# The low half of the attention probabilities, subtracted on GpSimd in place of VectorE

**Profile.** The page is one execution under the profiler, slowest core; times in us unless marked ns, Lnnn a source line. Parts: engine busy times, 40 slices in busy tenths (PEclk is TensorE's granted clock), DMA queues, the critical chain, the costliest instruction groups (busy, mean ns, idle before and its releaser), DMA issues.

```text
span 577.3 us, 15324 instructions
## 1 busy us (share of the span) xinstructions
PE 500.6 (87%) x5666; PEld 381.0 (66%) x5666; DVE 469.2 (81%) x1258; ACT 386.0 (67%) x779; POOL 94.2 (16%) x111
## 2 busy tenths in 40 slices
PE   3577789898998987999898989789898998989976
PEld 2455567676776765668676767567676776767653
DVE  6869698998889887698989889498998988798721
ACT  3666476868667675766768686376868766675722
POOL 7110110202020210202002020020202020110110
PEclk9798789999899989889998999789999998999989
DMA  7110000102010100101010010100101000000000
GB/s 155 30 57 1 19 20 28 31 2 57 2 48 9 39 19 23 40 2 37 22 37 19 3 55 3 41 20 21 37 2 56 3 20 2 20 1 20 2 18 19
DMA packets 34068, 15.03 MB, mean 26 GB/s; under 512 B 7956, under 2 KB 33856, under 8 KB 33984
## 3 DMA queue, kind: packets, MB, share of 16 engines
q1 hardware_dynamic: 31728, 13.61, 8.8%
q10 hardware_dynamic: 2256, 0.33, 0.4%
HBM read 9.74 MB, written 4.19 MB: 24 GB/s over the span
## 4 chain that ended last, share of the span: by engine, by line
PE 50%; DVE 19%; ACT 14%; issue 12%; POOL 3%; DMA 1%; ACTq 0%; DVEq 0%; POOLq 0%; SPq 0%
PE bank_e L1163 9%; ACT kh L482 7%; PE bank_d L1117 6%; PE o_ps L1101 5%; PE bank_d L1143 4%; PE st_ps L1082 4%; DVE kl L733 4%; ACT x2n L441 3%; PE bank_b L1062 3%; PE bank_c L1143 2%; POOL rstd L369 2%; PE bank_c L1132 2%; PE bank_a L1062 2%; DVE st L647 2%; PE st_ps L1085 2%
## 5 line engine op out<-in xcount | busy, mean ns | idle before, releaser
L508 ACT ACTIVATE ph<-st_ps 128x512 f16<-128x512 f32 x128 | 76.7, 600 | 74.6 <-PE st_ps L1085 74.6
L369 POOL TENSOR_TENSOR rstd<-var,half_power 128x4 f32<-128x4 f32 x32 | 38.2, 1193 | 444.9 <-DVE var L664 444.9
L761 DVE TENSOR_TENSOR pl<-pf,ph 128x512 f16<-128x512 f32 x128 | 86.7, 687 | 2.3 <-ACT pf L509 1.9
L509 ACT ACTIVATE pf<-st_ps 128x512 f32<-128x512 f32 x128 | 77.3, 604 | 0.0
L1082 PE MATMUL st_ps<-qm,kh 128*128 128x256 f16 x256 | 74.2, 290 | 0.3
L1085 PE MATMUL st_ps<-mT,pick 128*128 128x128 bf16 x512 | 74.0, 228 | 0.0
L1082 PE MATMUL st_ps<-qm,kl 128*128 128x256 f16 x256 | 73.9, 289 | 0.0
L1101 PE MATMUL o_ps<-vh,ph 128*128 128x34 f16 x512 | 58.4, 179 | 4.2 <-DVE pl L761 3.3
L1163 PE MATMUL bank_e<-wot,hid 128*128 128x128 f32 x512 | 60.7, 277 | 0.8 <-ACT hid L531 0.8
L1101 PEld LDWEIGHTS o_ps<-vh,ph 128*128 128x128 f16 x512 | 49.2, 96 | 16.8 <-issue 10.8
L1163 PEld LDWEIGHTS bank_e<-wot,hid 128*128 128x128 f32 x512 | 58.4, 192 | 1.9 <-ACT hid L531 1.5
(11 more groups left out here) (134 smaller groups left out, 1227.4 us busy)
## 6 DMA issues: line engine op xcount, KB each, us to landing
xt<-in_x SPq DMA_DIRECT2D x16, 256.0 KB, 2.9
ct<-in_ctx SPq DMA_DIRECT2D x16, 256.0 KB, 3.7
out<-ot SPq DMA_DIRECT2D x16, 256.0 KB, 2.5
wirows<-in_L_ffn_wi_W SPq DMA_DIRECT2D x1, 256.0 KB
worows<-in_L_ffn_wo_W SPq DMA_DIRECT2D x1, 256.0 KB
wq<-in_L_xattn_Wq ACTq DMA_DIRECT2D x2, 64.0 KB
wk<-in_L_xattn_Wkv ACTq DMA_DIRECT2D x2, 64.0 KB
perm<-in_wo_rows SPq DMA_DIRECT2D x1, 128.0 KB
```

The lines of the kernel that those rows point to most:

```text
L369: pool.tensor_tensor(to[:, :], var[:, :], half_power[:, :], ALU.pow).then_inc(done, 1)
L508: act.activation(ph[:, u % RING, :], st_ps[u % 2][:, :], ACT.Exp, scale=SCALE).then_inc(ph_ready, 1)
L509: act.activation(pf[:, u % RING, :], st_ps[u % 2][:, :], ACT.Exp, scale=SCALE).then_inc(pf_ready, 1)
L761: dve.tensor_tensor(pl[:, u % RING, :], pf[:, u % RING, :], ph[:, u % RING, :], ALU.subtract) \
```

**Old kernel.**

| | before |
|---|---|
| runs, us | 576.19, 579.54, 581.37 |
| median, us | 579.54 |
| span of the profiled execution, first to last instruction, us | 577.3 |
| TensorE matmul busy | 500.6 us, 87% |
| VectorE busy | 469.2 us, 81% |
| ScalarE busy | 386.0 us, 67% |
| GpSimd busy | 94.2 us, 16% |
| chain that ended last, by engine | TensorE 50%, VectorE 19%, ScalarE 14%, issue 12%, GpSimd 3% |

**Computes.**

```python
# attention half of the block: x + tanh(g_xattn) * xattn(layernorm(x), ctx)
q = (query @ Wq + bq).reshape(B, Tq, H, D)           # B=128, Tq=64, H=16, D=8
kv = (context @ Wkv + bkv).reshape(B, Tk, 2, H, D)
k = kv[:, :, 0]
v = kv[:, :, 1]
attn = softmax(einsum('bqhd,bkhd->bhqk', q, k) * D ** -0.5)
out = einsum('bhqk,bkhd->bqhd', attn, v).reshape(B, Tq, C)
return out @ Wo + bo
# feed-forward half: x + tanh(g_ffn) * ffn(layernorm(x))
# gate logits pick one of 8 experts per token; every expert is the same base
# layer plus its own rank-4 addition; relu; output projection
```

**Change tried.** The eight subtractions of a group are issued by GpSimd; their operands, their waits and their semaphore stay. On GpSimd three of them stand behind `rstd2_of`, two behind `add_bo` and three behind `add_wo_b`. All calls of `low` are taken out of VectorE's program (two are shown).

```diff
             def add_wo_b(i, reused):
...
+            def low(i, u, full):
+                pool.wait_ge(pf_ready, NU * i.n + u + 1)
+                if full or u >= RING:
+                    pool.wait_ge(pv_done, NU * i.n + u + 1 - RING)
+                pool.tensor_tensor(pl[:, u % RING, :], pf[:, u % RING, :], ph[:, u % RING, :], ALU.subtract) \
+                    .then_inc(pl_ready, 1)
+
             def body(i, ahead, behind, ahead2, reused=True):   # GpSimd
                 if behind:
                     rstd2_of(i.prev())
+                low(i, 0, behind)
+                low(i, 1, behind)
+                low(i, 2, behind)
                 if ahead:
                     add_bo(i.next(), reused)
+                low(i, 3, behind)
+                low(i, 4, behind)
                 if behind:
                     add_wo_b(i.prev(), reused)
+                low(i, 5, behind)
+                low(i, 6, behind)
+                low(i, 7, behind)
                 if ahead2:
                     rstd1_of(i.next().next())
...
             before, end = group(NG - 2), group(NG - 1)
             rstd2_of(before)
+            for u in range(6):
+                low(end, u, True)
             add_wo_b(before, True)
+            low(end, 6, True)
+            low(end, 7, True)
             rstd2_of(end)
             add_wo_b(end, True)
...
-            def low(i, u, full):                               # VectorE
-                dve.wait_ge(pf_ready, NU * i.n + u + 1)
-                if full or u >= RING:
-                    dve.wait_ge(pv_done, NU * i.n + u + 1 - RING)
-                dve.tensor_tensor(pl[:, u % RING, :], pf[:, u % RING, :], ph[:, u % RING, :], ALU.subtract) \
-                    .then_inc(pl_ready, 1)
...
                     ln2_variance(i.prev())
-                low(i, 0, behind)
-                low(i, 1, behind)
                 if ahead:
                     q_parts(i.next(), 0)
...
```

More of the change, by code:

```diff
@@ L873, in body @@
                     best_logit(i.prev())
-                low(i, 2, behind)
                 if behind:
@@ L879, in body @@
                     by_rank(i.prev())
-                low(i, 3, behind)
                 if behind:
@@ L886, in body @@
                     one_hot(i.prev())
-                low(i, 4, behind)
                 if behind:
@@ L895, in body @@
                     lora_low(i.prev())
-                low(i, 5, behind)
                 if ahead:
@@ L899, in body @@
                     maxima(i.next(), 2)
-                low(i, 6, behind)
                 invert_sums(i, 2)
@@ L908, in body @@
                     maxima(i.next(), 4)
-                low(i, 7, behind)
                 if ahead:
@@ L957, in _ @@
             before, end = group(NG - 2), group(NG - 1)
-            low(end, 0, True)
             residual(before)
@@ L963, in _ @@
             ln2_variance(before)
-            low(end, 1, True)
-            low(end, 2, True)
             invert_sums(end, 0)
             normalise(end, 0)
-            low(end, 3, True)
-            low(end, 4, True)
             invert_sums(end, 1)
             normalise(end, 1)
-            low(end, 5, True)
             gate_logits(before)
             best_logit(before)
-            low(end, 6, True)
             is_best(before)
@@ L984, in _ @@
             lora_low(before)
-            low(end, 7, True)
             invert_sums(end, 3)
```

**Effect.** New time over old: 1.0487, so slower.

| | before | after |
|---|---|---|
| median, us | 579.74 (4 runs) | 607.34 (4 runs) |
| ratio, 95% interval | | 1.0487 (1.0449 to 1.0526) |
| span of the profiled execution, us | 577.3 | 605.5 |
| TensorE matmul busy, us | 500.6 | 495.1 |
| VectorE busy, us | 469.2 | 421.3 |

The kernel is slower by 27.6 us. Ratios leave out one slow run at a lower granted clock (613.78 us, in the first experiment); all others were fast.

A forecast was written before the change was run, and what follows sets the result against it. The prediction took a chain through several engines as the bound: ScalarE's exponentials, the subtraction, TensorE's products, VectorE's next work. Over 15 groups, 2.4 us delay less 1.85 us credit gave about 8 us: 579.5 + 8 is 588 us, range 564 to 608.

The forecast's parts named there:

- a delay of 2.4 us a group at the start: Group start: first two subtractions wait behind GpSimd's power and multiply, end 3.1 us later; reciprocal and followers slide 2.0 to 2.5 us.
- a credit of 1.85 us: Later in the group, where VectorE is packed: three subtractions leave it, giving back about 3 x 0.62, or 1.85 us.
- The three subtractions in the middle: Those before the packed stretch, where VectorE waits for TensorE anyway: moving them was counted as nothing.
- The sum, 15 x 0.55 us: Over 15 overlapped groups: 15 x (2.4 - 1.85), about 8 us slower.
- The other side, about 560 us: Start delay absorbed down to 0.5 us, packed stretch gives 1.85 us a group; faster by over 1% had chance 0.27.

The follow-up runs named there:

- the first experiment: Changed kernel with the first two subtractions of every group but the last back on VectorE: 607.39 us, ratio 1.0465 to the kernel before.

**Why the forecast of 588 us was right in direction and far too small.**

The prediction said 588 us, 8 us slower; the change cost 27.6 us (607.34 against 579.74). The range of 564 to 608 held the time at its very edge. It set a delay of 2.4 us a group at the start, where the products wait longer, against a credit of 1.85 us for the work taken off VectorE. The direction was in part luck: with that delay at its measured 0.94 us and the credit as it stood, the sum would have come out some 14 us faster than before. A group below is one of the 16, counted from one residual addition of VectorE to the next.

The main cause, shown: two delays of about 1 us in each overlapped group (the first products wait behind GpSimd's power; VectorE's gate steps wait for the GpSimd operation in work), and a late start of the last group. With the subtraction kept on GpSimd, but its first two ahead of the power and the gate's small tiles in PSUM, the kernel took 578.74 us, the kernel before, run beside it, 581.09 (ratio 0.9971, 0.9944 to 0.9998), and a group at the full TensorE clock took 31.61 us, in the kernel before 31.63, in the changed one 33.55.

- *The first two subtractions come later, behind GpSimd's power, and VectorE's reciprocal and what follows it slide by 2.0 to 2.5 us.* The mechanism was right and the size too large. The prediction took 1.27 us for one subtraction, from GpSimd's adds; it takes a median of 1.16, and the power ahead of it took 1.01 in place of 1.35 us. The second subtraction ended 2.32 us later in the group, not 3.1. The reciprocal came 1.16 us later, not 2.0: before the change the products were done some 0.6 us before it, and it stood behind VectorE's own work on the queries. The gate logits, further behind, came 0.94 us later. There the per-head queries no longer met GpSimd's second bias add and took 1.58 in place of 2.40 us. With only the order turned (the two ahead of the power) a group at the full clock fell from 33.55 to 32.46 us.
- *Later in the group three subtractions of VectorE give back 1.85 us.* This step failed: nothing came back. From TensorE's transposes of the chosen experts' low-rank values to the residual addition a group takes 13.4 us before and after: VectorE's free time became waits for TensorE. With the subtraction left out on both engines the kernel still took 570.60 us, 0.4 to 0.6 us a group less at the full clock, and all of that lay ahead of the transposes; the stretch behind them stayed at 13.4 us.
- *The three subtractions in the middle count as nothing.* This step failed too. VectorE's 1.8 us there were freed, but its gate steps (a comparison, a ranking, the cast and the low half of the low-rank values) met GpSimd's operations and grew by 2.4 us (the four from 1.06 to 3.43 us together), and the stretch from the gate logits to the transposes became 1.0 us longer (7.00 us in place of 6.00). The prediction looked for a cost only in the subtraction itself, not in what a busy GpSimd does to VectorE's other operations. With four small tiles of the gate in PSUM the steps fell to 1.24 us together and TensorE's wait of 1.32 us for them went.
- *The sum, 15 x 0.55 us.* A group lost 1.9 us at the full clock: 0.94 at the start, 1.0 in the middle and nothing back. The last group, which the sum took as one of the others, lost 5.1 us: its first subtraction had run ahead of the residual and now stood behind the power, and TensorE waited 3.79 us for it.
- *The other side, about 560 us.* It needed the credit; even without any subtraction the kernel stays 10 us above it.

Each edit alone brought about 1.0 us in a group at the full clock, but the whole kernel moved little: 605.07 us with the tiles in PSUM alone, 603.38 with the order alone, 607.39 with the first two subtractions back on VectorE. In these kernels fewer groups ran at the full clock (4, 4 and 3 of 14, in the changed kernel 8). A group at a mean clock of 0.95 is mostly 1.0 to 1.8 us longer than one at the full clock; with the order alone one group, and with the two back on VectorE three, fell to 0.91 or 0.87 and took 36.3 to 38.1 us, besides the two that are long in every kernel. What makes the clock fall in one group and not in the next was not settled.

**What to carry to other kernels.**

Before work goes from VectorE to GpSimd, list what VectorE runs beside it with its inputs in SBUF, and what stands ahead of the work in GpSimd's own order: both turned work on an engine that had been 84% idle into delays on the chain. A credit for a freed engine counts only where a wait in that stretch ends on that engine last; here TensorE needed its 13.4 us anyway. Where TensorE's clock varies, compare single groups of equal clock before the total, since the total can hide a repair that worked.

**What the runs showed of the hardware that was not expected.**

VectorE and GpSimd hold each other up. In the changed kernel a comparison of 128x32 elements with both inputs in SBUF took 1.17 us in place of 0.18, and ended 0.05 us after the GpSimd add that had begun 0.15 us ahead of it. A reduction and the product with one operand in PSUM, in the same stretch, took 0.18 and 0.29 us, before 0.17 and 0.28. With its first input and its result in PSUM the comparison took 0.20 us beside the same add. It goes the other way too: GpSimd's power takes 1.01 us alone and 1.33 to 1.51 beside VectorE's subtraction. The Trainium skill (SBUF — State Buffer, section "Who interferes with whom") says that a VectorE instruction with two SBUF inputs contends with a GpSimd instruction that reads SBUF, and that the later one blocks until the first has ended; the trace agrees, with the 1.17 us and the common end. Two inputs are not the whole of it: the cast of 128x256 elements, with one input, went from 0.27 to 0.92 us while GpSimd was in work, and took 0.42 with that input in PSUM (0.39 where GpSimd was idle).

The subtraction over 128x512 took a median of 1157 ns on GpSimd and 684 on VectorE, 1.69 times as long. The Trainium skill (GPSIMD Engine Reference, section "Engine selection") puts GpSimd at about half of VectorE's speed for operations of two inputs; measured here it is somewhat better than that.

TensorE's granted clock fell in some groups and not in others of the same kernel. In the kernel before, TensorE waited 1.98 us for the transposed tile of the second layer norm and 6 of the first 14 groups ran at the full clock throughout; in the changed one it waited 1.25 us there, and 8 did. The run with the gate's tiles in PSUM kept the wait of 1.25 us and had none at the low-rank values behind it, and only 4 did. So the length of that wait alone does not explain it. Two neighbouring groups of the kernel before show the same: in the one from 132.88 TensorE waited 1.98 us for that tile until 143.78, and the clock stood at 1.2 GHz from about 145.5 to 149.0; in the one from 165.81 it waited 1.98 us until 176.70, and the clock stayed at 2.4 GHz.
